# Another order of work where three stages of a two-layer decoder begin and end

### What is the reference?

```python
x = x + L0_attn(layernorm(x))          # 16 heads of 64, one shared key and value head, causal, relative bias
x = x + L0_xattn(layernorm(x), ctx)    # 16 heads of 8, q, k, v and output with biases, mask added
x = x + L0_ffn(layernorm(x))
x = x + L1_attn(layernorm(x))          # two narrow self-attentions
x = x + L1_xattn(layernorm(x), ctx)    # 16 heads of 64
x = x + L1_ffn(layernorm(x))           # three products and tanh
...
def L0_ffn(x, clip_x, clip_down, w_gate, w_up, w_down):   # widths 128 -> 352 -> 128
    xq = act_fake_quant(x, clip_x)     # 8-bit steps; the scale comes from max|x| over the whole batch
    h = silu(xq @ q(w_gate).T) * (xq @ q(w_up).T)
    return act_fake_quant(h, clip_down) @ q(w_down).T     # again a maximum over the whole batch
```

### Which lines change?

VectorE's last rounds in self-attention get a list of their own. In cross-attention, so do the last rounds of TensorE and ScalarE, and the results of tiles 60 and 62 go to banks of the scores. In the feed-forward, VectorE makes the integers of group 0, three units instead of four stand before the first group (nine after the last), ScalarE does the first silu before the second group's copy, and its last two units stand between the two groups of integers.

```diff
-def skewed(eng, n, pieces, unroll=2):
+def skewed(eng, n, pieces, unroll=2, begin=0, end=None):
...
-    for u in range(n + deepest):
+    for u in range(begin, end or n + deepest):
...
                 skewed(dve, NT, [(7, turn_probs), (0, measure), (0, aggregate), (0, bucket_parts), (1, low_parts), (6, output_bias), (9, residual), (6, sums), (2, xT_low), (6, invert), (4, bias),
-                                 (4, row_max), (2, spread_bias), (0, ffn_weights), (0, value_biases)], 8)
+                                 (4, row_max), (2, spread_bias), (0, ffn_weights), (0, value_biases)], 8, 0, NT + 5)
+                skewed(dve, NT, [(9, residual), (6, sums), (6, invert), (7, turn_probs)], 8, NT + 5)
...
+        ALONE = NT - 4
+
+        def outcome_at(t):
+            if t < ALONE or t % 2:
+                return num, den
+            return ss[:, (t // 2) % 4, 0:P], ss[:, (t // 2) % 4, P:2 * P]
...
-                    after(pe, o_done, t, 1)
+                    after(pe, o_done, t, 1 if t <= ALONE else 2)
+                    if t >= ALONE:
+                        pe.wait_ge(biased, NT)
+                    num, den = outcome_at(t)
...
-                skewed(pe, NT, [(8, attend), (9, output), (3, scores), (6, turn_probs(0)), (1, turn), (2, project), (6, turn_probs(1))], 8)
+                skewed(pe, NT, [(8, attend), (9, output), (3, scores), (6, turn_probs(0)), (1, turn), (2, project), (6, turn_probs(1))], 8, 0, NT + 4)
+                skewed(pe, NT, [(6, turn_probs(0)), (6, turn_probs(1)), (8, attend), (9, output)], 8, NT + 4)
...
-                skewed(act, NT, [(1, apply), (11, apply_ffn), (5, exponent), (6, probsT(0)), (1, turned), (2, queries_keys), (2, values), (6, probsT(1))], 8)
+                skewed(act, NT, [(1, apply), (11, apply_ffn), (5, exponent), (6, probsT(0)), (1, turned), (2, queries_keys), (2, values), (6, probsT(1))], 8, 0, NT + 3)
+                skewed(act, NT, [(5, exponent), (6, probsT(0)), (6, probsT(1)), (11, apply_ffn)], 8, NT + 3)
...
-        EARLY = 4
+        EARLY = 3
...
+                dve.wait_ge(scales[0], 5)
+                dve.tensor_scalar(xr[:, 0, :], group_of(H, 0), sinv[:, 0:1], MAGIC, ALU.mult, ALU.add).then_inc(first_steps, 1)
+                dve.wait_ge(first_steps, 1)
+                dve.tensor_scalar(xr[:, 0, :], xr[:, 0, :], MAGIC + QMAX, MAGIC - QMAX - 1.0, ALU.min, ALU.max).then_inc(first_steps, 1)
+                dve.wait_ge(first_steps, 2)
+                dve.tensor_scalar(xq[:, 0, :], xr[:, 0, :], MAGIC, None, ALU.subtract).then_inc(first_done, 1)
                 dve.memset(HT[96:P, 2, :], 0.0).then_inc(zeroed, 1)
-                dve.wait_ge(scales[0], 5)
...
                 act.wait_ge(scales[0], 5)
-                skewed(act, NG, [(1, turned), (2, silu), (2, keys_values)], 4)
+                turned(0, 0)
+                silu(0, 0)
+                turned(1, 1)
+                keys_values(0, 0)
+                skewed(act, NG, [(1, turned), (2, silu), (2, keys_values)], 4, 3)
                 act.activation(spare[:, :], k["f_clip"][:, 0:1], ACT.Exp)
-                for unit in last_units:
+                for unit in last_units[:-2]:
                     key_value_unit(unit)
-                for g in range(OG):
-                    integers(g, g % 2)
+                integers(0, 0)
+                for unit in last_units[-2:]:
+                    key_value_unit(unit)
+                integers(1, 1)
```

More of the change, by code:

```diff
@@ L1619, in ffn @@
         d1, d2, dq_done, y_psum, scaled_down, x_done = sem("clip_high"), sem("rounded_down"), sem("quantised_down"), sem("y_psum"), sem("scaled"), sem("x")
+        first_steps, first_done = sem("first_steps"), sem("first_quantised")
         late_steps, late_done, blocks_done = sem("late_steps"), sem("quantised_late"), sem("constant_blocks")
@@ L1724, in rounded @@
                 def rounded(g, s):
-                    after(pool, q_done, g, 4)
+                    if g == 0:
+                        return
+                    if g == 4:
+                        pool.wait_ge(first_done, 1)
+                    after(pool, q_done, g - 1, 4)
                     pool.tensor_scalar(xr[:, s, :], group_of(H, g), sinv[:, 0:1], MAGIC, ALU.mult, ALU.add).then_inc(r1, 1)
                 def clipped(g, s):
-                    after(pool, r1, g)
+                    if g == 0:
+                        return
+                    after(pool, r1, g - 1)
                     gate(k, pool)
@@ L1735, in integers @@
                 def integers(g, s):
-                    after(pool, r2, g)
+                    if g == 0:
+                        return
+                    after(pool, r2, g - 1)
                     after(pool, t_psum, g, 4)
@@ L1753, in _ @@
                 qT, kz, vz = k["late_qT"], k["late_kz"], k["late_vz"]
-                pool.wait_ge(q_done, NG)
+                pool.wait_ge(q_done, NG - 1)
                 pool.memset(vz[:, :, :, :, :, :], 0.0).then_inc(blocks_done, 1)
@@ L1786, in turn @@
                         pe.wait_ge(e_done, 2)
-                    after(pe, q_done, g)
+                        pe.wait_ge(first_done, 1)
+                    after(pe, q_done, g - 1)
                     after(pe, t_done, g, 1)
```

### What does the profiler show before the change?

How to read it: one execution, slowest core, us unless ns; L and a number is a source line. 1 busy time by engine, 2 the same in 40 slices (tenths; PEclk the granted TensorE clock), 3 DMA queues, 4 the chain that set the end, 5 groups by cost and what they waited for, 6 DMA issues and landing times. The chain is left out here.

```text
span 1014.4 us, 44448 instructions; the slowest of 8 cores (1011.8 to 1014.4 us)
## 1 busy us (share of the span) xinstructions
PE 896.1 (88%) x17809; PEld 702.2 (69%) x17809; DVE 860.5 (85%) x1835; ACT 735.4 (73%) x1733; POOL 767.7 (76%) x990
## 2 busy tenths in 40 slices
PE   5899999999999999768999999999966665996886
PEld 4688888888888888646666666676732224885774
DVE  4999999999999998368999999999958896762884
ACT  4677777777777775248888888888847874884763
POOL 3888999999988887279999999999857516982332
PEclk9999999999999999959999999999979996998997
DMA  8500000000000000000010100101000000000000
GB/s 215 136 13 4 3 4 3 4 4 3 4 3 4 3 4 3 2 25 24 23 27 22 27 21 24 26 23 27 16 2 1 1 0 1 3 2 2 3 4 22
DMA packets 38831, 18.69 MB, mean 18 GB/s; under 512 B 16291, under 2 KB 38118, under 8 KB 38630
## 3 DMA queue, kind: packets, MB, share of 16 engines
q1 hardware_dynamic: 38196, 15.79, 6.2%
q10 hardware_dynamic: 434, 0.07, 0.0%
HBM read 15.32 MB, written 0.52 MB: 16 GB/s over the span
## 5 line engine op out<-in xcount | busy, mean ns | idle before, releaser
L879 POOL TENSOR_TENSOR sa_sc<-sa_sc,sa_rs 128x1024 f32<-128x1024 f32 x64 | 121.8, 1903 | 34.5 <-DVE sa_rs L803 34.5
L873 POOL TENSOR_TENSOR sa_sc<-sa_sc,sa_mx 128x1024 f32<-128x1024 f32 x64 | 122.8, 1919 | 12.0 <-DVE sa_mx L792 7.7
L621 PE MATMUL sa_misc<-w_h,sa_oT 128*128 128x128 f32 x1024 | 130.9, 281 | 0.5 <-DVE w_x L809 0.5
L1526 POOL TENSOR_TENSOR ca_sc<-ca_sc,ca_mx 128x1024 f32<-128x1024 f32 x64 | 121.8, 1903 | 3.6 <-DVE ca_mx L1451 3.2
L621 PEld LDWEIGHTS sa_misc<-w_h,sa_oT 128*128 128x128 f32 x1024 | 120.4, 193 | 2.3 <-issue 2.3
L574 PE MATMUL sa_qq<-sa_xT,w_a_wq 128*128 128x128 f16 x1536 | 108.1, 220 | 2.1 <-ACT sa_qT L679 1.7
L574 PEld LDWEIGHTS sa_qq<-sa_xT,w_a_wq 128*128 128x128 f16 x1536 | 96.3, 101 | 3.5 <-issue 2.4
L679 ACT ACTIVATE sa_qT<-sa_qq 128x512 f32<-128x512 f32 x128 | 76.1, 595 | 21.1 <-PE sa_qq L574 21.1
L1446 DVE TENSOR_TENSOR ca_sc<-ca_ss,ca_mask 128x1024 f32<-128x1024 f32 x64 | 77.7, 1214 | 9.8 <-PE ca_ss L1319 9.8
L1352 PE MATMUL ca_pp<-w_constant,ca_sc 128*128 128x128 f32 x512 | 83.8, 288 | 0.0
L777 DVE STREAM_TRANSPOSE sa_pt<-sa_sc 128x1024 f32<-128x1024 f32 x64 | 79.0, 1234 | 4.0 <-POOL sa_sc L879 4.0
(11 more groups left out here) (322 smaller groups left out, 2432.9 us busy)
## 6 DMA issues: line engine op xcount, KB each, us to landing
ca_contextT<-in_ctx_dram SPq DMA_DIRECT2D x64, 64.0 KB, 1.9
w_x<-in_x_dram SPq DMA_DIRECT2D x7, 512.0 KB, 9.4
ca_mask<-in_mask_BxSxS_ff_dram SPq DMA_DIRECT2D x64, 32.0 KB, 1.8
w_h<-in_L_attn_Wq_dram SPq DMA_DIRECT2D x1, 512.0 KB, 4.7
w_h<-in_L_attn_Wout_dram SPq DMA_DIRECT2D x1, 512.0 KB
raw_x_wq<-in_L_xattn_Wq_dram SPq DMA_DIRECT2D x1, 512.0 KB
raw_x_wk<-in_L_xattn_Wk_dram SPq DMA_DIRECT2D x1, 512.0 KB
raw_x_wv<-in_L_xattn_Wv_dram SPq DMA_DIRECT2D x1, 512.0 KB
```

The source lines that it names most:

```text
L621: last = pe.matmul(y_psum_at, oT[:, s, c, :], k["a_wo"][:, c, :], start=c == 0, stop=c == 7)
L873: pool.tensor_tensor(v, v, bcast(mx[:, t % 2, :], 2, S), ALU.subtract).then_inc(shifted, 1)
L879: pool.tensor_tensor(v, v, bcast(rs[:, t % 2, :], 2, S), ALU.mult).then_inc(prob_done, 1)
L1526: pool.tensor_tensor(sc[:, ring % 4, :, :], sc[:, ring % 4, :, :], bcast(mx[:, s, :], 2, S), ALU.subtract).then_inc(shifted, 1)
```

### How long did it take before?

| what | value |
|---|---|
| time, median of 3 runs (lowest, highest) | 1019.5 us (1018.39, 1074.68) |
| the profiled execution's own time, its span | 1016.17 us, 1014.4 us |
| spans of the 8 cores | 1011.8 to 1014.4 us |
| busy: PE, DVE, POOL, ACT | 896.1, 860.5, 767.7, 735.4 us |
| busy PE, DVE, ACT, POOL in 735 to 765 us | 19.01, 17.19, 16.01, 17.75 us |
| granted TensorE clock in 735 to 765 us and in 765 to 855 us | 0.83, 0.90 |
| sum of a tile's exponentials, DVE L797 | x64, mean 1208 ns |

### What happened to the run time?

About level: a run takes 0.29% more time than it did.

The changed kernel takes 1022.0 us (median of 20 runs) against 1019.6 us for the kernel before (20 runs). The ratio is 1.0029, 95% interval 1.0021 to 1.0037, or about 3 us slower. Some executions of either kernel were disturbed (up to 1096.2 us) and stand outside that ratio.

What follows compares the result with a forecast made beforehand. Most of the time was taken as rounds left alone, with chains between engines setting the pace at fills and drains. +1.1 - 1.2 - 2.0 + 0.5 = -1.6 us gave 1017.8 us, range 1014.5 to 1020.5.

Steps and rivals of the forecast that it cites:

- Self-attention drain: Last self-attention rounds: transpose of tile 62 slips about 1.5 us, last attend moves from 414.88 to about 416.0, 1.1 us lost.
- strongest way to a slower kernel: Self-attention drain loses 3 us, late products at lower clock, feed-forward rounds absorb the early start: about 1021 us; no separate chance.
- Cross-attention drain: Last cross-attention rounds: score banks let even and odd tiles alternate, some given back; 1.2 us gained.
- Start of the feed-forward: Before the first group: one unit fewer, first silu ahead of second group's copy; first group about 2.0 us sooner, carried on.
- End of the feed-forward: Two units before the last integers push them and the down product by about 0.5 us, a loss.
- The second layer: Layer after the feed-forward: the prediction's sum has no term for it.

### Why was the prediction wrong?

A gain of 1.6 us was predicted (1017.8 us, range 1014.5 to 1020.5); the changed kernel took 1022.0 us and lost 3 us. The main cause of the loss is VectorE's new order in the last self-attention rounds, the drain of that stage. It lengthened them from 15.4 to 19.9 us. With the old order put back and everything else of the change kept, they took 15.4 us and the kernel 1017.15 us, against 1017.67 us for the kernel before on that chip (ratio 0.9992, where the whole change has 1.0029); with the new order alone, the kernel took 1023.04 us (ratio 1.0059).

- **Self-attention drain, predicted 1.1 us lost, measured 4.5: the step that failed.** In the prediction the transpose of tile 62 slipped by 1.5 us behind the last tile's sum and reciprocal, and the last transpose stood behind the residual of tile 61, whose product waited for that slip. The second half came true. In the first the wait was wrong, and one term was missing. First, the slip was 2.1 us, and the sum did not make it. The residual of tile 60, first in the new order, is not in the predicted chain; it waited for GpSimd's copy of x (2.49 us of idle VectorE), and sum, reciprocal and transpose stood behind it. With the residuals moved last, that transpose was as early as in the kernel before (3.49 and 3.50 us after the sum of tile 62). So the order itself cost 1.9 us and not 1.1. Second, the clock was left out of the sum. TensorE idled 3.8 us, the granted clock fell to half, and one attend and one output product took 2.01 and 3.78 us instead of 1.12 and 2.05. With TensorE kept busy in that wait by 48 unused products, both ran at full clock and the drain took 17.3 us, so 2.6 us of the 4.5 are the clock. The prediction named this fall of the clock only as its strongest way to a slower kernel, outside its range, at 3 us for the whole drain; the other half of that rival, that the feed-forward would absorb its early start, did not happen. The Trainium skill ("TensorE: Matmul & The Clock Gate", section "HAM oscillation — how this bites in real kernels") has idle gaps between bursts of products put TensorE back to the lower clock, so that the next burst starts slow; the trace agrees, with 3.78 us idle and then a clock of 0.50 throughout the next 6.5 us.
- **What in the order did it.** With the residual moved from first to last in the new list, the drain took 13.6 us and the kernel 1016.2 us, ratio 0.9979 (0.9965 to 0.9992) to the kernel before. Against the changed kernel only the residuals had moved, and the drain fell by 6.3 us: having them in front is the loss. Against the old order the sum also stands ahead of the transpose, and the drain is 1.8 us shorter; which of the two moves gained this was not separated.
- **Cross-attention drain, predicted 1.2 us gained, measured 1.05.** Right. The last attends no longer wait for the division of the tile before (1.50 and 1.76 us apart instead of 2.64).
- **Start of the feed-forward, predicted 2.0 us gained, measured 2.06 up to the first silu.** Right, and nearly all was carried on: the rounds after it took 0.32 us longer.
- **End of the feed-forward, predicted 0.5 us lost, measured 0.52.** Right: the last integers stand directly behind ScalarE's two units.
- **The second layer, predicted unchanged, measured 0.75 us longer.** This was not in the sum. The low-clock stretch around the end of the feed-forward grew from 20.5 to 23.9 us in the profile's clock records of every core. In the kernel with the new self-attention order alone, six cores had the stretch of 20.5 us and took 174.0 to 174.4 us from there to the end; the two with 23.9 us took 175.3 and 175.4. This ties the loss to the length of the stretch, though no run changed that stretch alone. All eight cores had 23.9 us only in the kernels with the edits of cross-attention and the feed-forward: in all four of them, whatever the order in self-attention, with medians of 175.3 to 175.5 us. Which of these edits lengthens it stays open.

With the drain at 4.5 instead of 1.1 us and the other stretches at 1.2 us more, the predicted gain of 1.6 us becomes the measured loss of 3 us.

### What carries over to other kernels?

In the last rounds of a pipeline an in-order engine should first do what another engine waits for; a piece that itself waits for a product (here the residual, which nothing needed soon) goes last. Before moving a piece forward, list all its waits: here the one that ended last was a small copy on GpSimd, not the product. And price a new idle gap of TensorE with the clock: here the gap's own cost of 1.9 us brought 2.6 us more in slowed products.

### What did the runs show of the hardware?

A fall of the clock cost nothing or all of its slowdown, depending on the product it fell on. In the kernel before, TensorE idled 1.31 and 1.74 us in the same rounds, and on core 1 the output product of tile 61 also ran at the low clock:

```profile
409.70 1.12 PE L606 MATMUL sa_oo<-sa_pt,sa_kv 32*64 32x256 f32 x32 [1.74 <-DVE sa_pt L777]
410.75 3.51 PE L621 MATMUL sa_misc<-w_h,sa_oT 128*128 128x128 f32 x16
...
414.54 1.12 PE L606 MATMUL sa_oo<-sa_pt,sa_kv 32*64 32x256 f32 x32 [0.28 <-DVE sa_pt L777]
```

It took 3.51 us instead of 2.05, and still the drain was 15.37 us, the same as on cores 0, 5 and 7 of the same execution, whose clock did not fall there, because TensorE would have waited for the last transpose anyway: its wait shrank from 1.74 to 0.28 us. On cores 2 and 6 the low clock fell on the product of tile 62, with nothing to hide it (3.41 us instead of 2.05 on core 2), and the drain took 16.7 and 16.8 us.
